# Sparse attention on eight cores: the reciprocal of the softmax sums in four parts, set between the chunk maxima

**Profiler page.** One profiled execution on the slowest core, in us unless ns is written; L12 is line 12 of the kernel. 1 busy time (PEld: TensorE's weight loads), 2 busy tenths in 40 slices (PEclk: granted clock), 3 DMA queues, 4 the chain that ended last, 5 costly groups with the idle time before them and its releaser, 6 DMA issues.

```text
span 3800.7 us, 35951 instructions; the slowest of 8 cores (3760.1 to 3800.7 us)
## 1 busy us (share of the span) xinstructions
PE 2700.4 (71%) x11590; PEld 1113.1 (29%) x11824; DVE 1293.5 (34%) x2443; ACT 557.0 (15%) x814; POOL 566.7 (15%) x1077
## 2 busy tenths in 40 slices
PE   5656677766665666656875776677577798996898
PEld 2222222222222222222322332233233343443443
DVE  0222200001112222226655655665665311212347
ACT  0000000000000000002332342233233200000335
POOL 3222333333333323220000000000000000000000
PEclk9888889898888888887987997898798898998999
DMA  9777789889877777770000000000000179766645
GB/s 143 107 103 116 116 129 137 130 135 139 133 113 115 117 112 115 113 116 13 1 1 1 1 1 1 1 1 1 1 1 1 23 156 191 167 135 162 184 145 229
DMA packets 183058, 342.57 MB, mean 90 GB/s; under 512 B 21088, under 2 KB 86880, under 8 KB 173408
## 3 DMA queue, kind: packets, MB, share of 16 engines
q0 software_dynamic: 154512, 252.25, 43.9%
q1 hardware_dynamic: 19152, 71.23, 5.3%
q10 hardware_dynamic: 9216, 16.78, 1.4%
HBM read 558.81 MB, written 33.55 MB: 156 GB/s over the span
## 4 chain that ended last, share of the span: by engine, by line
PE 48%; DMA 22%; DVE 16%; issue 8%; another core or an unknown queue 2%; POOL 1%; ACT 1%; DVEq 0%; SPq 0%; POOLq 0%; ACTq 0%
PE pw L555 10%; DMA wqt<-wqT 9%; PE pq L235 6%; DVE rz L431 6%; PE pk L139 5%; DMA wkvt<-wkT 5%; PE ps L321 4%; DMA wkvt<-wvT 4%; PE pso L362 4%; PE psz L364 4%; PE pst L351 3%; PE pB L802 3%; DVE Cm L398 3%; PE pst L345 3%
## 5 line engine op out<-in xcount | busy, mean ns | idle before, releaser
L139 PE MATMUL pk<-xbt,wkvt 128*128 128x512 bf16 x2006 | 512.8, 404 | 202.8 <-DMA wkvt<-wkT 87.0
L235 PE MATMUL pq<-xot,wqt 128*128 128x512 bf16 x2008 | 505.9, 399 | 181.4 <-DMA wqt<-wqT 148.4
L462 ACT ACTIVATE PT<-pst 128x512 bf16<-128x512 f32 x632 | 377.5, 597 | 804.0 <-PE pst L351 762.9
L555 PE MATMUL pw<-wring,Qfm 128*128 128x512 bf16 x2007 | 450.9, 385 | 26.4 <-DVE zst L567 17.3
L321 PE MATMUL ps<-KV,Qfm 128*128 128x512 bf16 (+1 forms) x633 | 239.3, 428 | 314.2 <-DVE Cm L398 295.8
L398 DVE TENSOR_REDUCE Cm<-ps 128x32 f32<-128x512 f32 (+1 forms) x640 | 382.2, 633 | 152.8 <-PE ps L321 135.5
L139 PEld LDWEIGHTS pk<-xbt,wkvt 128*128 128x128 bf16 x2048 | 195.3, 102 | 519.0 <-issue 349.4
L235 PEld LDWEIGHTS pq<-xot,wqt 128*128 128x128 bf16 x2048 | 193.7, 101 | 496.2 <-issue 324.1
L431 DVE RECIPROCAL rz<-psz 128x512 f32<-128x512 f32 x64 | 214.9, 3358 | 302.1 <-PE psz L364 302.0
L555 PEld LDWEIGHTS pw<-wring,Qfm 128*128 128x128 bf16 x2048 | 202.0, 99 | 275.2 <-issue 40.1
L532 POOL DMA_DIRECT2D wring<-woP x32 | 16.9, 529 | 1753.3 <-remote 1340.5
(11 more groups left out here) (103 smaller groups left out, 2174.0 us busy)
## 6 DMA issues: line engine op xcount, KB each, us to landing
xot<-xoT POOLq DMA_DIRECT2D x256, 256.0 KB, 5.4
xbt<-xbT POOLq DMA_DIRECT2D x256, 128.0 KB, 5.6
wkvt<-wkT POOLq DMA_DIRECT2D x128, 256.0 KB, 7.2
wkvt<-wvT POOLq DMA_DIRECT2D x128, 256.0 KB, 6.9
wqt<-wqT POOLq DMA_DIRECT2D x256, 128.0 KB, 6.4
wring<-woP POOLq DMA_DIRECT2D x32, 1024.0 KB, 9.4
wres<-xo ACTq DMA_DIRECT2D x64, 256.0 KB, 7.8
zscr<-zst SPq DMA_DIRECT2D x64, 256.0 KB, 7.6
```

The source lines that it names most:

```text
L139: ins = te.matmul(pk[kb][:], wkvt[b][:, kb * 128:(kb + 1) * 128], xbt[b][:], start=(ch == 0), stop=(ch == 31))
L235: ins = te.matmul(pq[ob * 2 + hf][:], wqt[b][:, ob * 128:(ob + 1) * 128], xot[b][:, hf * 512:(hf + 1) * 512], start=(ch == 0), stop=(ch == ...
L462: sc.activation(PT[r % 6][:], pst[r % 2][:], AF.Exp).then_inc(ex, 1)
L555: ins = te.matmul(pw[i][:], OB[:, h * OWN + i * 128: h * OWN + (i + 1) * 128], ring[:, p % 3, c, :], start=(h == 0), stop=(h == 31))
```

**Starting point.**

| what | value |
|---|---|
| time, median of 2 runs | 3816.61 us (3792.56 to 3840.66) |
| the profiled execution: its time, and the span of its slowest core | 3802.31 us, 3800.7 us |
| spans of the 8 cores | 3760.1 to 3800.7 us |
| mean granted TensorE clock of the cores | 0.877 to 0.887 |
| busy of the span: TensorE, VectorE, ScalarE, GpSimd | 71%, 34%, 15%, 15% |
| chain that ended last: TensorE, DMA, VectorE | 48%, 22%, 16% |
| of it line 431 (reciprocal), line 398 (chunk maxima) | 6%, 3% |

**Computes.**

```python
scores = einsum('bhqd,bhkd->bhqk', q, k) / sqrt(128)       # 32 heads, 8 KV heads
masked = where(causal, scores, NEG)
chunk_max = masked.reshape(b, 32, s, s // 16, 16).max(-1)  # chunks of 16 keys
_, topk_idx = top_k(chunk_max, 8)
allowed = causal & (chunk in topk | k_pos < 128 | k_pos > q_pos - 128)
attn = softmax(where(allowed, scores, NEG))
out = einsum('bhqk,bhkd->bhqd', attn, v)
```

**Patch.** Before, VectorE did norm(s) as a whole between select(s + 1) and select(s + 2). After, it goes straight into select(s + 2) and does there, behind each of the first four chunk maxima, the reciprocal of one quarter of the 512 columns of step s's sums (128 columns, one query head), and behind the fourth the multiplication. Every select has at least four pieces. The norms of the last two steps are done at the end, their reciprocals in four parts too.

```diff
@@ -387,7 +387,7 @@
                     pe_maskT(s + 1)
             pe_context(*lag)
 
-        def dve_select(s):
+        def dve_select(s, before):
             t, p = tiles[s], s % 2
             n = t * 8
             for k, (h, o, w) in enumerate(pieces[s]):
@@ -398,6 +398,10 @@
                 vec.tensor_reduce(Cm[p][:, h, o // 16:(o + w) // 16],
                                   ps1[u % 2][:, 0:w].rearrange("p (c k) -> p c k", k=16),
                                   AX.X, ALU.max).then_inc(cm, 1)
+                if before is not None and k < 4:
+                    dve_inverse(before, k)
+                    if k == 3:
+                        dve_norm(before)
             vec.wait_ge(cm, piece_end[s])
             vec.tensor_tensor(Cm[p][:, :, 0:8], Cm[p][:, :, 0:8], con["pad"][:], ALU.add).then_inc(cb, 1)
             vec.wait_ge(cb, s + 1)
@@ -423,13 +427,17 @@
             vec.scalar_tensor_tensor(M[p][:, :, 0:n], sel[:, :, 0:n], -1e30,
                                      ngm[:].to_broadcast([128, 4, n]), ALU.add, ALU.min).then_inc(md, 1)
 
+        def dve_inverse(s, h):
+
+            if h == 0:
+                vec.wait_ge(av, slot_end[s])
+                if s:
+                    vec.wait_ge(oev, s)
+            vec.reciprocal(rz[:, h * 128:(h + 1) * 128], psz[s % 2][:, h * 128:(h + 1) * 128]).then_inc(zr, 1)
+
         def dve_norm(s):
             g, i = steps[s]
-            vec.wait_ge(av, slot_end[s])
-            if s:
-                vec.wait_ge(oev, s)
-            vec.reciprocal(rz[:], psz[s % 2][:]).then_inc(zr, 1)
-            vec.wait_ge(zr, s + 1)
+            vec.wait_ge(zr, 4 * (s + 1))
             vec.tensor_mul(Qv[:, 4 * g:4 * g + 4, i * 128:(i + 1) * 128],
                            pso[s % 2][:].rearrange("p (h q) -> p h q", q=128),
                            rz[:].rearrange("p (h q) -> p h q", q=128)).then_inc(oev, 1)
@@ -438,10 +446,12 @@
             for j in range(2):
                 vec.memset(M[j][:], 0.0).then_inc(clear, 1)
             vec.wait_ge(clear, 2)
-            dve_select(0)
-            for s in range(NS):
-                if s + 1 < NS:
-                    dve_select(s + 1)
+            dve_select(0, None)
+            for s in range(1, NS):
+                dve_select(s, s - 2 if s >= 2 else None)
+            for s in (NS - 2, NS - 1):
+                for h in range(4):
+                    dve_inverse(s, h)
                 dve_norm(s)
 
         def act_maskT(s):
```

**After the run.** The kernel now needs 4.5% less time.

After: 3613.94 us (median of 2 runs, 3606.26 to 3621.61), before 3816.61 us; ratio 0.9546, 95% interval 0.9485 to 0.9606. Measured again beside the last of the experiments, the ratio was 0.9586 (0.9505 to 0.9668). In some executions of any of these kernels the cores of one die show a lower clock; ratios are of the other executions alone, and stage times, counts and timelines of dies without it. The two medians are 202.7 us apart; the ratio makes 173 us of 3816.61 us, and what attention lost agrees with the ratio.

A forecast was written before the change was run, and what follows sets the result against it. It took TensorE's in-order wait for the first chunk maximum behind VectorE's whole norm as the bound in attention. 63 steps x 1.9 us = 120 us off about 3805 gave 3690 us, range 3610 to 3772.

The forecast's parts named there:

- Which wait ends last: Attention: TensorE's third score piece waits for the first chunk maximum, which stands behind the whole norm; 4.7 us in each step.
- The work of VectorE stays: Attention: the change removes no work of VectorE; four short reciprocals cost perhaps 0.3 us more per step than one.
- The rival that it named: Attention: VectorE limits the pieces, waits only move; 0.4 us per step remain, about 3780 us; within 2% had chance 0.25.
- 2 us gained a step: Attention: gain counted per step against 4.7 us of wait and perhaps 1 us of slow matmuls behind it.
- 1.9 with the short steps: Attention: us gained per step, with less in short steps whose mask ends last; 63 x 1.9 = 120 us.
- a wait of 4.7 us that shrinks to 2 or 3: Attention: TensorE's 4.7 us wait per step leaves about 2 to 3 us in longer steps, broken into short ones.
- 1 us of slow matmuls: Attention: matmuls behind the wait take 0.63 us instead of 0.38 for a while; perhaps 1 us per step.
- 0.3 us for the quarters: VectorE's norm in attention: four short reciprocals cost perhaps 0.3 us more per step than one long one, an estimate.
- The mask in short steps: Attention: less than 2 us is gained in short steps, whose mask ends last; 1.9 us per step used over 63.

The follow-up runs named there:

- the last of the experiments: Against the kernel before: whole norm moved behind the fourth chunk maximum, plus 11 extra matmuls behind the fourth slot where the next select has 8 pieces or more; ratio 0.9575.

**Why the prediction was right, and where its size was off.**

It forecast 3690 us (3610 to 3772), 120 us off about 3805; measured were 3614 us. The ratio of 0.9546 makes that 173 us off 3817, as much as attention lost; the two medians alone are 203 us apart. The direction and the range held, the range by only 4 us.

**Main cause.** TensorE goes in order, and in every step its third score piece stood behind VectorE's whole norm, a reciprocal and a multiplication of 4.05 us. The change cuts that block into pieces with a chunk maximum between them, so that TensorE always gets a bit of work: its waits for maxima fall from 294.8 us (longest 4.6) to 164.0 us (longest 1.4), and its clock falls to 1.2 GHz far less often behind them (granted clock of attention 0.85 before, 0.95 after). Attention took 173 us less; what lies outside it on the slowest core changed by 2 us. The two effects are about equal. With the order of before, and only extra matmuls that compute nothing of use put into the wait, attention took 92 us less: that is the clock alone. In the change itself some 370 fewer matmuls of 128x512 per core are slow, at 0.215 us each some 80 us, and TensorE waits 100 us less for maxima and mask together (336 to 236 us); the 180 us of both are near the 173 measured.

**Which wait ends last.** The prediction said that the first maximum stands behind the whole norm and that each step pays some 4.7 us for it. Right: before, 62 waits of 3.5 to 4.6 us for a maximum stand in 63 steps, the rest of the 294.8 us is short ones. The norm moved as one block behind the first maximum still left 272 us of waits, and gained 28 us of attention; behind the fourth maximum it gained 118 us; in four parts 173 us.

**The work of VectorE stays.** Right: 793 us busy in attention before, 785 after. The rival that it named, that VectorE's sum limits the stretch of pieces and the waits merely move on, is true for a part only: the mask at the end of short steps is waited for 72 us instead of 41, and 164 us of waits for maxima remain. By that rival 0.4 us a step would have been gained; measured were 173 / 63 = 2.75.

**The step that was mis-sized.** The prediction counted 2 us gained a step, and 1.9 with the short steps. This sum lies below its own terms: a wait of 4.7 us that shrinks to 2 or 3, and 1 us of slow matmuls, are 2.7 to 3.7 us, or 2.4 to 3.4 with its 0.3 us for the quarters; it does not say what the rest is lost to. Measured were 173 / 63 = 2.75 us, inside that. Of the terms, the remaining wait is 164 / 63 = 2.6 us in the mean, but on core 7 it is 3.5 us in the steps of 12 and 16 pieces, where 2 to 3 were forecast, and less in the others. The clock gave 1.3 us a step (80 us by the count of slow matmuls) to 1.5 (92 us with the extra matmuls) instead of 1. The quarters, set at 0.3 us a step, cost 0.04 us (3.50 against 3.46 us from the reciprocal to the multiplication, in a kernel with the quarters alone, which ran at 1.0004 of before). The mask in short steps, for which it took off 0.1 us a step, took back 31 / 63 = 0.5 us: in steps of four pieces VectorE's work up to the mask is as long as before, and TensorE, which now comes there earlier, waits up to 6.5 us for it.

**The clock, by the rows.** Before, behind a wait of 4.64 us, matmuls of 128x512 took 0.63 us where others took 0.38. On each of the two cores counted (3 and 6), all of the 62 long waits before are followed by such slow matmuls. With extra matmuls in that wait, everything else in place, those behind it took 0.38 us, and the kernel 0.973 of its time. The Trainium skill, page "TensorE: Matmul & The Clock Gate", section "What's actually happening", says: "the default state is throttled, and activity releases the throttle". The trace agrees: it was the idleness, not the wait for VectorE as such, that made the later matmuls slow. By the Trainium skill, the same page, section "HAM oscillation — how this bites in real kernels", a wait that comes back each round costs the slow start each round. The trace agrees: attention's steps paid it 62 times, some 92 us in all by the kernel with the extra matmuls.

**What stays open.** The mask wait of short steps (up to 6.5 us after the change, followed by matmuls of 0.63 us too) was not taken away in any run, so what it costs is only read from the waits.

**What to carry to other kernels.**

When an in-order engine waits for a long operation of another engine, look at what the small results behind that operation would release: an operation that is not urgent can be cut up and put between the urgent ones. The cutting cost almost nothing here (0.04 us for four parts of a 3.36 us reciprocal); in short steps, though, 31 us of the wait only moved on to the mask behind it. Price such a wait with the slow matmuls that follow it, not by its length alone: here they were about half of the gain. A few matmuls that do nothing, put into the wait, measure that price without touching the order.

**What the runs showed of the hardware that was not expected.**

- A kernel with 1008 useless matmuls (16 in each of 63 steps) is faster than without them, 0.9728 (0.9693 to 0.9763), because those behind the wait run at 2.4 GHz.
- The reciprocal splits almost for free: four of 128 columns back to back need 3.50 us up to the next operation, one of 512 columns 3.46 us. Put between maxima, a quarter is recorded as 0.94 us, but it starts 0.55 us behind the start of a maximum of 0.63 us (at 2004.89 and 2004.34 us of the trace after), so the records overlap and their sum overstates the cost.
- Waits of about 1 us did not always leave the clock up. In one step after the change TensorE waited 2.54 us for the mask and 0.61 us for its copy, with matmuls of 0.38 us behind them; then the pieces waited 1.14, 1.03 and 0.96 us within some 6 us, and the matmuls that followed the last of these were at 1.2 GHz:

```profile
2010.17 1.18 PE L321 MATMUL ps<-KV,Qfm 128*128 128x512 bf16 x2 [0.96 <-DVE Cm L398]
...
2011.68 0.63 PE L364 MATMUL psz<-PT,ones_sb 128*128 128x512 bf16 x1
```
